# A two-part graph network on one core: the first column of the last stage is built among the steps of layer 1

### What does this kernel compute?

```python
for l in range(2):                                   # attention layers
    neigh  = x[row] @ Wn[l] + bn[l]                  # row = src, col = dst
    score  = sigmoid(x[col] @ Wa[l, :D] + neigh @ Wa[l, D:] + ba[l])[:, None]
    agg    = segment_sum(neigh * score, col)
    h      = gelu(x @ Ws[l] + bs[l] + agg / (segment_sum(score, col) + 1e-6)) + x
    x      = layer_norm(h, gamma[l], beta[l])
x = layernorm(x_input + x)
h = x @ kernel1                                      # last layer
out = segment_sum(edge_vals[:, None] * h[edge_col], edge_row)
x = layernorm(x + relu(out + bias1))
```

### What was edited?

- Builds 0 to 4 (column 0) are made among the steps of layer 1: VectorE makes the keys, the one-hots and the weighted keys of a build after three different steps (`early_build`), TensorE builds after steps 177, 179, 193, 211 and 231, and ScalarE copies three steps later.
- `ENDING` now has the builds 5 to 9 (column 1), the 14 transposes of column 0 (`column`) and its seven products (`product`, in banks 2 and 3, started into `accT` by ScalarE). `columns_loop` starts with column 2.
- So that W has room beside C, C lies in five chunks of 625 targets each; a copy that crosses from one chunk to the next is split in two.
- Chunk 7 sums in banks 2 and 3 in place of 4 and 5. The input is reloaded in five parts, each to a place that is free by then.
- In the part ahead of the steps, two copies of transposed edges that shared one group of counts are spread over single groups, and the squares and the count of caught edges are split and come later.

```diff
...
     END = [max(n for n, s in enumerate(STEPS) if s[0] == c) + 1 for c in range(CHUNKS)]
-    SUM_BANK = [0, 2, 0, 2, 0, 2, 0, 4, 0, 2]
+    SUM_BANK = [0, 2, 0, 2, 0, 2, 0, 2, 0, 2]
     STEP_OF = {s: n for n, s in enumerate(STEPS)}
     for q, at in ((0, 196), (1, 202), (2, 226)):
         place(at, ("turn", q, 2), 7)
         place(at + 3, ("last", q, 2), 7)
-    ENDING = [("sums", CHUNKS - 1), ("build", 0), ("turn", 3, 2), ("residual", CHUNKS - 1), ("build", 1), ("last", 3, 2),
-              ("outer", CHUNKS - 1), ("build", 2), ("again", CHUNKS - 1), ("turn", 4, 2), ("last", 4, 2), ("build", 3), ("turn", 5, 2), ("last", 5, 2),
-              ("build", 4), ("turn", 6, 2), ("last", 6, 2)]
+    KEY_STEP = (128, 150, 186, 204, 224)
+    BUILD_STEP = (177, 179, 193, 211, 231)
+    ENDING = [("sums", CHUNKS - 1), ("column", 0), ("column", 1), ("gelu", CHUNKS - 1), ("product", 0), ("build", 5), ("column", 2), ("product", 1),
+              ("residual", CHUNKS - 1), ("turn", 3, 2), ("last", 3, 2), ("column", 3), ("product", 2), ("norm", CHUNKS - 1), ("build", 6),
+              ("column", 4), ("product", 3), ("outer", CHUNKS - 1), ("turn", 4, 2), ("last", 4, 2), ("column", 5), ("product", 4), ("build", 7),
+              ("again", CHUNKS - 1), ("column", 6), ("turn", 5, 2), ("last", 5, 2), ("product", 5), ("build", 8), ("turn", 6, 2), ("last", 6, 2),
+              ("product", 6), ("build", 9)]
     for item in ENDING:
         if item[0] in ("turn", "last"):
             place(NSTEPS, item, 7)
...
         below = cut(P, COLS * T).rearrange("p (c b) -> p c b", b=T)
-        C = flat[0:P, 0:-(-T * CW // 4)].bitcast(U8)[:, 0:T * CW].rearrange("p (r c) -> p r c", r=T)
+        C_WORDS = -(-T * JC // 4)
+        C_WIDE = [JC] * (NJ - 1) + [GROUPS * GC - (NJ - 1) * JC]
+        counts = [flat[0:P, j * C_WORDS:j * C_WORDS + -(-T * w // 4)].bitcast(U8)[:, 0:T * w].rearrange("p (r c) -> p r c", r=T)
+                  for j, w in enumerate(C_WIDE)]
+        spare = (NJ - 1) * C_WORDS + -(-T * C_WIDE[-1] // 4)
+        assert spare + JT * D <= 20352
+        slot1 = GW * HV // 2
+        x_of = [hot[:].bitcast(F32)[0:P, slot1:slot1 + JT * D], hot[:].bitcast(F32)[0:P, slot1 + JT * D:slot1 + 2 * JT * D],
+                flat[0:P, spare:spare + JT * D], hot[:].bitcast(F32)[0:P, slot1:slot1 + JT * D],
+                nb[0:P, 2 * KEYS * GW:2 * KEYS * GW + JT * D]]
+        x_of = [v.rearrange("p (t d) -> p t d", d=D) for v in x_of]
         cut = Carve()
...
         NEAR_AT = 5
         FIRST_UNITS = [("wide", u, 0) for u in range(NBU)]
         AFTER = {k: [("logit", q, 0) for q in span_of] for k, span_of in enumerate(((0, 1), (2, 3), (4, 5), (6,)))}
-        AFTER.update({KEYS_AT + 1 + q: [("edges", q, h) for h in HALVES] for q in range(2)})
+        AFTER.update({KEYS_AT + 1 + 2 * q + k: [("edges", q, h)] for q in range(2) for k, h in enumerate(HALVES)})
+        CATCH_AT = (KEYS_AT, KEYS_AT + 5)
         UNITS = FIRST_UNITS + [u for g in sorted(AFTER) for u in AFTER[g]]
         assert max(AFTER) < READY[0] and READY[0] * GW <= NEAR * P
         GENERAL_UNITS = [[("self", q, 0) for q in range(BANKFULS)],
...
+        FIRST_BANK = (2, 3)
         def columns_loop(eng, column):
-            column(1, 1, 5, 1)
             column(2, 0, 5, 2)
             with eng.Fori(0, (LAST - 3) // 2) as i:
...
             with sp.If(fast == 1):
-                sp.wait_ge(A_bank, 3 * GROUPS + FREE_A)
-                early = T - JT
-                for r0, r1 in ROWS:
-                    sp.dma_start(x_in[r0:r1, 0:early, :], x.rearrange(tiles, p=P)[r0:r1, 0:early, :]).then_inc(x0_in, 16)
+                def reload(j):
+                    for r0, r1 in ROWS:
+                        sp.dma_start(x_of[j][r0:r1], x.rearrange(tiles, p=P)[r0:r1, j * JT:(j + 1) * JT, :]).then_inc(x0_in[j], 16)
+                reload(2)
                 sp.wait_ge(B_mm, END[NJ - 1] + FREE_B)
-                for r0, r1 in ROWS:
-                    sp.dma_start(x_tail[r0:r1], x.rearrange(tiles, p=P)[r0:r1, early:T, :]).then_inc(x0_in, 16)
+                reload(4)
+                sp.wait_ge(C_bank, 3 * 2 + FREE_C)
+                reload(0)
+                reload(1)
+                sp.wait_ge(new_x, NJ + 1)
+                reload(3)
             with sp.If(fast == 0):
                 for l in range(PASSES):
...
                 if before:
-                    pe.wait_ge(B_ev, before[-1] + 1)
-                if SUM_BANK[c] == 4:
-                    for i, p in enumerate(PIECES):
-                        if PIECE_BANK[i] in (4, 5):
-                            last_of = p
-                    pe.wait_ge(pc_sv, copied_count(("mixed", BANKFULS - 1, 1)))
-                    pe.wait_ge(pc_sa, copied_count(("logit", BANKFULS - 1, 1)))
+                    pe.wait_ge(pre_gelu, before[-1] + 1)
             if c >= NJ and r % PER_BANK == 0:
                 wait_copied(pe, ("mixed", r // PER_BANK, 1))
...
+        def early_slot(G):
+            return 1 if G == 1 else 0
+        def build(pe, G, slot, i):
+            w0, w1 = SPLIT[i]
+            pe.wait_ge(C_hot, G + 1)
+            pe.wait_ge(C_ev, G * 3 + (i + 1))
+            for w in range(w0, w1):
+                for j in range(2):
+                    last = pe.matmul(ps[:, BUILD_BANK[i], (w - w0) * KEYS:(w - w0 + 1) * KEYS], HI[:, slot, w, :],
+                                     KW[:, slot, w, j, :], start=(j == 0), stop=(j == 1))
+            last.then_inc(C_bank, 1)
         def attention_products(pe):
             pe.wait_ge(w_in[L - 1], LOADS[L - 1])
             pe.wait_ge(wide_ok, L)
             wait_units(pe, len(UNITS) - 1)
             pe.sem_inc(B_mm, FREE_B)
+            pe.sem_inc(C_bank, FREE_C)
             for n in range(NSTEPS):
                 attention_step(pe, n)
+                for G, at in enumerate(BUILD_STEP):
+                    if at == n:
+                        if G == 0:
+                            pe.wait_ge(A_ev, 3 * GROUPS + FREE_AEV)
+                            pe.wait_ge(pc_sv, copied_count(("mixed", BANKFULS - 1, 1)))
+                            pe.wait_ge(pc_sa, copied_count(("logit", BANKFULS - 1, 1)))
+                        for i in range(3):
+                            build(pe, G, early_slot(G), i)
                 for G, at in COUNT_AT.items():
                     if at == n:
...
-            pe.wait_ge(B_ev, CHUNKS - 2)
+            def first_column_product(q):
+                pe.wait_ge(C_tev, 2 * q + 2 + FREE_TEV)
+                if q == 0:
+                    pe.wait_ge(C_h, 1)
+                    pe.wait_ge(pre_gelu, CHUNKS)
+                elif q >= 2:
+                    pe.wait_ge(C_add, FREE_ADD + q - 1)
+                n = len(span(q)) * P
+                for k in range(2):
+                    last = pe.matmul(ps[:, FIRST_BANK[q % 2], 0:n], hcur[:, 0, k, :],
+                                     WT[k][:, q * PER_BANK:q * PER_BANK + len(span(q)), :].rearrange("p r c -> p (r c)"),
+                                     start=(k == 0), stop=(k == 1))
+                last.then_inc(C_o, 1)
+            pe.wait_ge(pre_gelu, CHUNKS - 1)
             for item in ENDING:
                 if item[0] == "build":
                     for i in range(3):
-                        build(item[1], item[1] % 2, i)
+                        build(pe, item[1], item[1] % 2, i)
+                elif item[0] == "column":
+                    for k in range(2):
+                        turn(0, item[1], k, 15 + FREE_CEV, 2 * item[1] + k, TURN_BANK[k])
+                elif item[0] == "product":
+                    first_column_product(item[1])
                 elif item[0] in ("turn", "last"):
                     piece(pe, PIECE_NO[item])
-            pe.wait_ge(B_ev, CHUNKS)
+            pe.wait_ge(pre_gelu, CHUNKS)
             pe.wait_ge(pc_sa, copied_count(("last", BANKFULS - 1, 2)))
             columns_loop(pe, column)
...
                 n = (w1 - w0) * WIN
-                nc.scalar.copy(C[:, :, G * GC + WIN * w0:G * GC + WIN * w0 + n],
-                               ps[0:P, 4 + i, 0:n * T].rearrange("p (c r) -> p r c", r=T)).then_inc(A_ev, 1)
+                sums = ps[0:P, 4 + i, 0:n * T].rearrange("p (c r) -> p r c", r=T)
+                c0 = G * GC + WIN * w0
+                j = min(c0 // JC, NJ - 1)
+                here = n if j == NJ - 1 else min(n, (j + 1) * JC - c0)
+                last = nc.scalar.copy(counts[j][:, :, c0 - j * JC:c0 - j * JC + here], sums[:, :, 0:here])
+                if here < n:
+                    last = nc.scalar.copy(counts[j + 1][:, :, 0:n - here], sums[:, :, here:n])
+                last.then_inc(A_ev, 1)
+        def build_copy(act, G, g, par, i):
+            w0, w1 = SPLIT[i]
+            act.wait_ge(C_bank, G * 3 + (i + 1 + FREE_C))
+            n = (w1 - w0) * WIN
+            c0 = g * GC + WIN * w0
```

(113 more changed lines are left out.)

### Where does the old version spend its time?

How to read it: one execution, slowest core, us unless ns; L and a number is a source line. 1 busy time by engine, 2 the same in 40 slices (tenths; PEclk the granted TensorE clock), 3 DMA queues, 4 the chain that set the end, 5 groups by cost and what they waited for, 6 DMA issues and landing times.

```text
span 870.3 us, 21208 instructions
## 1 busy us (share of the span) xinstructions
PE 722.5 (83%) x8649; PEld 619.0 (71%) x8649; DVE 751.8 (86%) x1138; ACT 552.3 (63%) x985; POOL 84.1 (10%) x83
## 2 busy tenths in 40 slices
PE   0664888778786799999889974899999999999993
PEld 0543888678776799899788874777777777777761
DVE  2897999999999977777887889889999999999846
ACT  0367667877766776767958753665555655555545
POOL 2772000100000000000110012000000000000003
PEclk9875999999999899999999995999999999999996
DMA  7220000000000020000000000000000000000003
GB/s 190 57 50 13 1 2 2 2 2 2 2 1 2 2 60 15 3 2 1 1 2 2 1 1 1 2 2 2 2 2 0 0 0 0 0 0 2 2 1 76
DMA packets 15555, 10.94 MB, mean 13 GB/s; under 512 B 2939, under 2 KB 14340, under 8 KB 15479
## 3 DMA queue, kind: packets, MB, share of 16 engines
q1 hardware_dynamic: 11491, 6.85, 3.2%
q0 software_dynamic: 2080, 1.69, 0.8%
q10 hardware_dynamic: 1908, 1.32, 0.6%
HBM read 7.43 MB, written 2.40 MB: 11 GB/s over the span
## 4 chain that ended last, share of the span: by engine, by line
PE 42%; DVE 40%; ACT 7%; issue 6%; DMA 2%; POOL 2%; DVEq 0%; SPq 0%; ACTq 0%
DVE hot L1165 17%; PE ps L775 14%; PE ps L639 11%; DVE score_bufs L1182 10%; PE ps L755 7%; PE ps L764 6%; DVE nb L1325 2%; PE ps L618 2%; ACT score_bufs L936 2%; DVE stats L1229 1%; POOL rstd L551 1%; DMA xs<-in_x_dram 1%; ACT xs L948 1%; ACT L936 1%; DVE xa L1336 1%
## 5 line engine op out<-in xcount | busy, mean ns | idle before, releaser
L639 PE MATMUL ps<-nb,score_bufs 125*125 125x129 f32 x2500 | 319.2, 283 | 63.3 <-DVE score_bufs L1182 61.8
L639 PEld LDWEIGHTS ps<-nb,score_bufs 125*125 125x125 f32 x2500 | 296.5, 193 | 80.2 <-DVE score_bufs L1182 67.5
L1165 DVE TENSOR_TENSOR hot<-edge_pairs,iota 128x3200 f16<-128x3200 bf16 (+1 forms) x252 | 319.3, 1312 | 19.0 <-PE ps L618 11.4
L936 ACT ACTIVATE score_bufs<-ab,nb 125x625 f32<-125x625 f32 x250 | 197.9, 819 | 48.4 <-PE ps L639 47.6
L1182 DVE TENSOR_TENSOR score_bufs<-score_bufs,arena 125x625 f32<-125x625 f32 x250 | 194.4, 803 | 38.5 <-ACT score_bufs L936 37.8
L775 PE MATMUL ps<-arena,hcur 125*128 125x500 f32 (+1 forms) x350 | 146.4, 544 | 0.2 <-ACT arena L1015 0.2
L1015 ACT COPY arena<-ps 125x500 f32<-125x500 f32 (+1 forms) x175 | 86.4, 537 | 83.7 <-PE ps L764 83.1
L1007 ACT ACTIVATE arena<-ps 125x450 f32<-125x450 f32 x189 | 89.9, 527 | 54.8 <-PE ps L755 54.3
L922 ACT CAST arena<-ps 125x450 uint8<-125x450 f32 x189 | 84.5, 527 | 60.8 <-PE ps L618 60.8
L755 PEld LDWEIGHTS ps<-nb,hot 128*128 128x128 f16 x3150 | 93.8, 97 | 28.8 <-issue 17.8
L755 PE MATMUL ps<-nb,hot 128*128 128x50 f16 x3150 | 97.2, 186 | 18.4 <-DVE nb L1325 12.5
(11 more groups left out here) (129 smaller groups left out, 380.5 us busy)
## 6 DMA issues: line engine op xcount, KB each, us to landing
xs<-in_x_dram SPq DMA_DIRECT2D x1, 1400.0 KB
out_dram<-so SPq DMA_DIRECT2D x6, 224.0 KB
hot<-in_x_dram SPq DMA_DIRECT2D x1, 1120.0 KB
arena<-in_dst_dram SPq DMA_DIRECT2D x2, 350.0 KB
arena<-in_src_dram SPq DMA_DIRECT2D x1, 350.0 KB
edge_numbers<-arena ACTq DMA_DIRECT2D x1, 350.0 KB
arena<-in_edge_weight_dram SPq DMA_DIRECT2D x1, 350.0 KB
edge_weight_parts<-arena ACTq DMA_DIRECT2D x1, 350.0 KB
```

The lines of the kernel that those rows point to most:

```text
L639: last = pe.matmul(ps[0:P, SUM_BANK[c] + k // 3, (k % 3) * (D + 1):(k % 3 + 1) * (D + 1)], SC[n % RING][:, k * P:(k + 1) * P], nbl[:, r, 0 ...
L936: nc.scalar.activation(SC[n % RING], ab[:, j * JC:(j + 1) * JC], ACT.Sigmoid, bias=NB[l][:, r, B:B + 1]).then_inc(B_s, 1)
L1165: return nc.vector.tensor_tensor(to.rearrange("q w (v u) -> q w v u", u=2), at.rearrange("q (w u) -> q w u", u=2).unsqueeze(2).to_broadcas ...
```

### How long did it take before?

| | |
|---|---|
| time, median of 3 runs | 873.78 us (871.6 to 875.58) |
| the profiled execution | 872.15 us, span 870.3 us |
| granted TensorE clock, mean | 0.942 |
| TensorE busy | 722.5 us (83%) |
| VectorE busy | 751.8 us (86%) |
| ScalarE busy | 552.3 us (63%) |
| chain of waits, by engine | TensorE 42%, VectorE 40%, ScalarE 7%, issue 6% |

### What was predicted before the run?

It took TensorE as nearly full in layer 1's steps and VectorE as the bound in the ending. Steps 9, ending -16.5 and edge copies -2 sum to -9.5 us, so 864.3 us, 8 times in 10 between 857 and 871.

### Did it help?

Run time went down by 1.4%.

The changed kernel takes 861.49 us (859.77 to 863.74, 4 runs) against 873.62 us before (the median of 4 runs; with 3 of them it was the 873.78 above): the ratio is 0.9862, with a 95% interval of 0.9840 to 0.9884, 12.1 us less. The profiled execution took 859.77 us with a span of 858.0 us.

The account below looks back on a forecast made before the run.

Parts of the forecast that it names:

- VectorE was said to be the bound at the end: Ending: VectorE ran ten builds and the last norm there; five builds less save 19.6 us if it stays the bound.
- The ending was expected to run 3 us longer: Ending: it runs some 3 us past VectorE's 30 us, so 16.5 us are saved of the 19.6.
- The transposes were said to fill the gap: Ending: column 0's transposes need nothing of the last norm, fill TensorE's standing time, and the clock should fall less.
- The steps of layer 1 were said to grow by 9 us: Layer 1 steps: TensorE's 7.3 us mostly doesn't fit, VectorE's 20 us mostly does; with late scores, 9 us more.
- The edge copies ahead of the steps: Before the steps: spreading these copies takes away most of VectorE's 2.66 us wait, saving 2 us.
- The split byte copies and the reloads: Changed copies and input reloads: claimed to lie off the path, with no term in the sum.
- The strongest way to slower: Layer 1 steps: builds starve the ring of scores, 4 us extra TensorE each, 29 us in all: 884 us; slower 0.06.

### Why was the prediction right in its time and wrong in its reasons?

The forecast was 864.3 us, 9.5 us less, and 12.1 us less was measured. The cause of the gain is that column 0's transposes and products, and the builds of column 1, now run inside the ending, where TensorE had stood while the last chunk's norm went its way. (Column 0's builds had to move into the steps for that, since W must be built before it is transposed.) A whole column period of 24.5 us is gone, and the ending grew from 35.0 to 39.6 us: 19.9 us less. It was shown by taking this filling away and leaving the five builds among the steps: 870.9 us, a ratio to before of 0.9975 in place of 0.9862, so 9.9 of the 12.1 us were gone. With the builds back in the ending as well it was 871.7, the same; the 2 us left come from the other parts of the change. Moving VectorE's builds out of the ending won nothing by itself: the steps grew by 10.0 us and the end shrank by 9.7. The filling also kept the granted clock at 1.00. By an estimate from the durations of the same operations at either clock, that is up to 3.8 of the 9.7 us by which the filling shortens the end (49.3 to 39.6); no run parts it from the overlap.

Point by point:

- *VectorE was said to be the bound at the end, so five builds less would save 19.6 us.* Wrong as a mechanism, and near the measured 19.9 by chance. VectorE bound the ending (33.9 of 35.0 us busy), but the column behind it was bound by TensorE, with 24.50 us busy in 24.50 against VectorE's 19.0. What went was TensorE's column. With the five builds left among the steps but the filling taken out, VectorE had 34.0 us to do at the end, which still took 49.3 us; with 33.9 us and the filling it took 39.6.
- *The ending was expected to run 3 us longer, for 16.5 us saved.* It ran 4.6 us longer, and the saving was 19.9, since the column removed is 24.5 us and not VectorE's 19.6. The mis-sized term is this one, by 3.4 us. The 4.6 us can be read from the trace. VectorE stood 5.4 us before the scaling by gamma in the last chunk's norm, where it had stood 0.8 before. GpSimd had the norm's factors (`nmr`) ready at 538.0 us, but ScalarE took the norm up at 542.63, since in its order the norm stands behind the transfer of column 0's third product, and that waited for TensorE; before the change it took the norm up within 0.1 us. GpSimd and ScalarE:

```profile
537.29 0.69 POOL L579 TENSOR_TENSOR nmr<-nmean,rstd 125x5 f32<-125x5 f32 x1
...
542.06 0.68 ACT L1094 ACTIVATE xa<-ps,bi 128x500 f32<-128x500 f32 x1 [1.01 <-PE ps L832]
542.63 2.02 ACT L1016 ACTIVATE xs<-xs,nmr,rstd 125x128 f32<-125x128 f32 x5
```

VectorE:

```profile
544.69 0.82 DVE L1319 TENSOR_TENSOR xs<-xs,gam 125x640 f32<-125x640 f32 x1 [5.40 <-ACT xs L1016]
```

  Another order in the ending, with the norm ahead of that product, wasn't tried.
- *The transposes were said to fill the gap, and the clock to fall less.* Right. Before, the granted clock was 0.71 over the ending's 35.0 us; with the filling it was 1.00 over all 39.6, and with the filling taken out and the builds among the steps 0.59 over 24.5. In the kernel before, the fall cost about 1.1 us behind the ending, as an estimate from two kernels: the granted clock was 0.73 from 554 to 560 us, where column 0's transposes began, and that column took 24.5 us at a mean of 0.93. With the builds put back into the ending of the changed kernel the same column ran at 1.00 and took 23.4. The first 16 and the first 8 transposes of column 0 in these two kernels:

```profile
554.00 3.70 PE L764 MATMUL ps<-ident,arena 125*125 125x125 f32 x16
```

```profile
555.32 1.12 PE L795 MATMUL ps<-ident,arena 125*125 125x125 f32 x8
```

- *The steps of layer 1 were said to grow by 9 us, 7.3 of them TensorE's own work on a nearly full engine, with VectorE's 20 us fitting into its room.* The size was right (8.3 us net, 10.0 for the builds alone) and the engine wrong. With 22 of 25 windows of TensorE's early builds left out the steps were 0.4 us shorter; with VectorE's keys and one-hots of those builds cut to one window they were 4.6 us shorter; with ScalarE's copies cut, 1.2. (The cuts were made one at a time; 3.8 us are left that none of them took, and VectorE's weighted keys weren't cut.) A busy share of 93% on TensorE and 79% on VectorE over the stage hid that the chunk norms crowd VectorE in parts of it: between steps 180 and 192 it was busy 16.36 of 16.90 us before the change. There the moved one-hots stand end to end with products. That stretch took 5.3 us longer with the change (22.1 against 16.9), and 2.2 of these went when the keys and one-hots were thinned. Its window before, then lines of the changed kernel's timeline:

```profile
419.30:436.20 16.90, 14.57 (x114) 13.12 (x115) 16.36 (x54) 15.36 (x25) 4.11 (x4) 1.00 0.00 1
```

```profile
429.91 0.81 DVE L1258 TENSOR_TENSOR score_bufs<-score_bufs,arena 125x625 f32<-125x625 f32 x1
430.64 0.81 DVE L1241 TENSOR_TENSOR hot<-edge_pairs,iota 128x1250 f16<-128x1250 bf16 x1
...
433.44 0.80 DVE L1258 TENSOR_TENSOR score_bufs<-score_bufs,arena 125x625 f32<-125x625 f32 x1
434.16 1.81 DVE L1241 TENSOR_TENSOR hot<-edge_pairs,iota 128x3200 f16<-128x3200 bf16 x1
...
438.81 1.45 DVE L1370 TENSOR_TENSOR nb<-hot,weight_pairs 128x2500 f16<-128x2500 f16 x1
```

  The two builds whose VectorE part lies at steps 128 to 154 cost less: steps 125 to 176 took 68.2 us against 67.1 before, 1.1 us for two builds, and that 1.1 went when the one-hots were thinned.
- *The edge copies ahead of the steps were to save 2 us.* Right: with the old order alone put back, VectorE waited 2.7 us again, its first 26 one-hots took 40.0 us in place of 37.2, and the kernel took 864.9 us.
- *The split byte copies and the reloads were said to lie off the path.* In layer 0, where the split copies are, 2.5 us were lost: its steps grew from 260.6 to 263.1 us. Neither the moved builds nor the order ahead of the steps is the cause, since layer 0 took 263.3 us with the builds back and 263.8 with the old order back. The size is loose, as there is one trace of the kernel before, and layer 0 took 261.9 us in the kernel without the filling, whose work in layer 0 is the same. What is left is the counts in chunks, whose copies take 538 ns in the mean on ScalarE against 527 before, or the split copies among them; neither was tried alone, so the cause stays open.
- *The strongest way to slower was that each build would cost TensorE 4 us more than its own work.* It didn't come: all five builds together cost the steps 10.0 us, where this way would have cost 29.

Set side by side, the gain was put 3.4 us too low at the end, 0.6 too low ahead of the steps and 0.6 behind the ending, the cost in layer 1 was put 0.7 too high, and 2.5 us of cost in layer 0 were missed: the sum is 2.8 us off, as 9.5 is from the 12.3 between the two traces. That the forecast came so near is in part luck: the end, its largest term, was worked out from a bound that the column behind the ending didn't have.

### What carries over to other kernels?

Where a pipeline of equal periods follows a stretch of dependent short operations, put the first period's work inside that stretch: a whole period goes, which here was worth 24.5 us less the 4.6 by which the stretch grew. Moving work from one full stage to another wins only what fits between; ask of each stage which engine is full in each part of it, not over its mean. And when an estimate takes a stage's length from one engine's load, look whether the stretch behind it has the same bound.

### What was not expected of the hardware?

- The steps began at 80.1 to 80.4 us or at 82.7 to 82.8 us in kernels with the same first part as the changed one. Some 1.6 us of the difference were there when VectorE began on the fetched edges (31.4 to 31.6 us against 33.0 to 33.3). One time of a whole execution can't tell 2 us, while the steps of layer 1 took 180.66 to 180.68 us in the three kernels that share them (the changed one, the one without the filling, and the one with the old order ahead of the steps).
- A granted clock of 0.59 in the ending with the builds among the steps and nothing filled in, where TensorE was busy 10.41 of 24.5 us; its last 8.1 us ran at 0.50, the lower level of 1.2 GHz. With the same norm but 29.47 us of TensorE's work in 39.6 the clock was 1.00 throughout. Work that had no hurry kept the clock up for the pieces behind the norm: eight matmuls of them took 1.11 us in place of 2.04.
